# Two-layer cross attention on one core: the order in which SyncE issues the first row copies, the second block's loads and the last weight load

## The edit

The four copies of block 0 and the four loads of block 1 are issued after `raw(5)`, ahead of `place(1)`, all copies first and then all loads. Round -1 no longer issues them. `raw(6)` moves from round -1, at (1, 4), to the start of round 0, behind the first unit's `turn`. The helpers `load` and `keep` move up unchanged.

```diff
             sp.wait_ge(s_clear, 9)
             raw(4)
             place(0)
             raw(5)
+            for t in range(TILES):
+                keep(0, t)
+            for t in range(TILES):
+                load(1, t)
             place(1)
             sp.dma_start(cols[:, BO, :], bo.rearrange("(k p) -> p k", p=P),
                          allow_slow_non_contiguous=True).then_inc(s_bo, 16)
...
             def round_(m):
                 late = m == BLOCKS
+                if m == 0:
+                    raw(6)
                 for layer in range(2):
                     for u in range(UNITS):
...
                         elif at == (0, 4):
-                            keep(m + 1, 0)
+                            if m >= 0:
+                                keep(m + 1, 0)
                         elif at == (0, 5):
-                            load(m + 2, 0)
+                            if m >= 0:
+                                load(m + 2, 0)
...
                         elif at == (1, 4):
                             if late:
                                 store(m - 2, 2)
-                            if m == -1:
-                                raw(6)
```

More of the change, by code:

```diff
@@ L382, in place @@
                     sp.dma_start(v[p0:p0 + b - a, :, s, :], src[a:b, :, h, :]).then_inc(s_place, 16)
[L384 to L392, removed]
             def load(b, t):
@@ L414, in keep @@
                 sp.dma_start(xin[:, t, :], xnew[:, t, :]).then_inc(s_xin[t], 16)
+            sp.wait_ge(s_clear, 9)
+            raw(4)
+            place(0)
+            raw(5)
+            for t in range(TILES):
+                keep(0, t)
+            for t in range(TILES):
+                load(1, t)
+            place(1)
+            sp.dma_start(cols[:, BO, :], bo.rearrange("(k p) -> p k", p=P),
+                         allow_slow_non_contiguous=True).then_inc(s_bo, 16)
+            for c, src in enumerate((lng, lnb)):
+                sp.dma_start(rows_bc[:, 1 + c, :], src.partition_broadcast(P)).then_inc(s_rows, 16)
             def store(b, t):
@@ L473, in round_ @@
                         elif at == (0, 4):
-                            keep(m + 1, 0)
+                            if m >= 0:
+                                keep(m + 1, 0)
                         elif at == (0, 5):
-                            load(m + 2, 0)
+                            if m >= 0:
+                                load(m + 2, 0)
                         elif at == (0, 6):
-                            keep(m + 1, 1)
+                            if m >= 0:
+                                keep(m + 1, 1)
                         elif at == (0, 7):
-                            load(m + 2, 1)
+                            if m >= 0:
+                                load(m + 2, 1)
                             store(m - 2, 1)
                         elif at == (1, 0):
-                            keep(m + 1, 2)
+                            if m >= 0:
+                                keep(m + 1, 2)
                             if m >= 0:
@@ L486, in round_ @@
                         elif at == (1, 1):
-                            load(m + 2, 2)
+                            if m >= 0:
+                                load(m + 2, 2)
                             if not late:
@@ L490, in round_ @@
                         elif at == (1, 2):
-                            keep(m + 1, 3)
+                            if m >= 0:
+                                keep(m + 1, 3)
                         elif at == (1, 3):
-                            load(m + 2, 3)
+                            if m >= 0:
+                                load(m + 2, 3)
                             if m >= 0:
```

## The program it belongs to

```python
def layer0(x, xf):                        # B=4, T=2048, N=77, D=512
    xn = layernorm(x, gamma_x, beta_x)
    fn = layernorm(xf, gamma_f, beta_f)
    q, k, v = (heads(a) for a in (xn @ Wq, fn @ Wk, fn @ Wv))
    w = softmax(einsum('bthd,bnhd->btnh', q, k) / sqrt(32), axis=2)
    return x + einsum('btnh,bnhd->bthd', w, v).reshape(B, T, D)

def layer1(x, kv):
    Q, K, V = (heads(a @ W.T + b) for a, (W, b) in zip((x, kv, kv), split(W_qkv, b_qkv)))
    attn = softmax(einsum('bhqd,bhkd->bhqk', Q, K) / sqrt(32))
    y = merge(einsum('bhqk,bhkd->bhqd', attn, V)) @ W_o.T + b_o + x
    return (y - mean(y)) / sqrt(var(y) + 1e-5) * ln_gamma + ln_beta
```

## Baseline

| what | value |
|---|---|
| median of three runs | 1133.63 us (1130.73 to 1137.61) |
| time of the profiled execution | 1132.53 us |
| its span in the profile | 1130.8 us |
| TensorE matmul busy, share of the span | 1018.9 us, 90% |
| VectorE, GpSimd, ScalarE busy | 893.6, 722.8, 632.5 us |
| turning DMA (`probT<-part`), median from issue to landing | 2.7 us, 512 of them |
| TensorE busy, 88 to 96 us | 0.00 us |
| granted TensorE clock, 88 to 96 us | 0.50 |
| TensorE busy, 120 to 130 us | 10.00 us |

### Profiler output for the unedited kernel

The page is one execution under the profiler, slowest core; times in us unless marked ns, Lnnn a source line. Parts: engine busy times, 40 slices in busy tenths (PEclk is TensorE's granted clock), DMA queues, the critical chain, the costliest instruction groups (busy, mean ns, idle before and its releaser), DMA issues.

```text
span 1130.8 us, 27304 instructions
## 1 busy us (share of the span) xinstructions
PE 1018.9 (90%) x10256; PEld 808.1 (71%) x10256; DVE 893.6 (79%) x1860; ACT 632.5 (56%) x991; POOL 722.8 (64%) x977
## 2 busy tenths in 40 slices
PE   5983989999899999999899999999999999998975
PEld 4772767777677777777777777777777777776764
DVE  5855578888878888888888888888888888888675
ACT  3534355656555655656565656566566656565442
POOL 4205355686758577685768586776767685867664
PEclk9976899999989999999999999999999999999888
DMA  7637367575756778585766677584757587565533
GB/s 258 205 91 158 102 135 145 101 172 102 160 122 144 139 139 168 107 167 99 165 127 160 123 158 147 117 163 108 176 110 164 112 170 136 120 127 99 112 81 85
DMA packets 394403, 154.75 MB, mean 137 GB/s; under 512 B 362733, under 2 KB 363245, under 8 KB 394273
## 3 DMA queue, kind: packets, MB, share of 16 engines
q1 hardware_dynamic: 394273, 153.02, 64.0%
HBM read 29.69 MB, written 21.32 MB: 45 GB/s over the span
## 4 chain that ended last, share of the span: by engine, by line
PE 67%; DVE 10%; DMA 7%; ACT 5%; issue 4%; POOL 3%; SPq 2%; POOLq 0%; DVEq 0%; ACTq 0%
PE misc L673 33%; PE misc L784 14%; PE heads_out L824 9%; PE scores L806 7%; DMA probT<-part 5%; PE misc L770 4%; DVE prob L1145 2%; ACT part L942 1%; DVE top L1137 1%; DVE xT L1117 1%; DMA xin<-xnew 1%; DVE zc L1107 1%; DVE stat L1122 1%; ACT xT L925 1%; ACT prob L943 1%
## 5 line engine op out<-in xcount | busy, mean ns | idle before, releaser
L596 POOL TENSOR_TENSOR part<-prob,part 128x616 f16<-128x616 f32 x256 | 337.4, 1318 | 299.6 <-ACT prob L943 286.0
L673 PE MATMUL misc<-xT,w_q 128*128 128x512 f32 x1536 | 402.1, 408 | 4.0 <-DVE xT L1117 3.9
L673 PEld LDWEIGHTS misc<-xT,w_q 128*128 128x128 f32 x1536 | 280.6, 191 | 74.2 <-DVE xT L1117 4.9
L942 ACT ACTIVATE part<-prob 128x616 f16<-128x616 f32 x256 | 182.7, 714 | 194.8 <-DVE prob L1145 142.2
L824 PEld LDWEIGHTS heads_out<-v_now,probT 128*128 128x128 f16 x3840 | 161.9, 99 | 118.3 <-issue 75.6
L824 PE MATMUL heads_out<-v_now,probT 128*128 128x66 f16 (+1 forms) x3840 | 190.5, 203 | 57.9 <-DMA probT<-part 28.8
L784 PE MATMUL misc<-w_o,cT 128*128 128x512 f32 x768 | 208.8, 412 | 16.8 <-DVE xT L1117 9.2
L1145 DVE TENSOR_TENSOR prob<-scores,top 128x616 f32<-128x616 f32 x256 | 203.4, 795 | 8.3 <-POOL part L596 3.7
L923 ACT ACTIVATE q_all<-misc,cols 128x512 f16<-128x512 f32 x128 | 88.1, 688 | 209.2 <-PE misc L673 209.2
L1137 DVE TENSOR_REDUCE top<-scores 128x8 f32<-128x616 f32 x256 | 199.3, 779 | 0.9 <-PE scores L806 0.9
L943 ACT ACTIVATE prob<-prob 128x616 f32<-128x616 f32 x256 | 180.1, 703 | 0.0
(11 more groups left out here) (89 smaller groups left out, 911.3 us busy)
## 6 DMA issues: line engine op xcount, KB each, us to landing
xnew<-x SPq DMA_DIRECT2D x64, 256.0 KB, 3.0
xin<-xnew SPq DMA_DIRECT2D x64, 256.0 KB, 2.6
result<-zc SPq DMA_DIRECT2D x64, 256.0 KB, 3.3
probT<-part SPq DMA_TRANSPOSE x512, 2.7
value_images<-v_now SPq DMA_DIRECT2D x2, 1584.0 KB, 7.9
v_now<-value_images SPq DMA_DIRECT2D x8, 396.0 KB, 3.6
x<-w_turned SPq DMA_DIRECT2D x3, 1024.0 KB, 6.7
k_now<-k_all SPq DMA_DIRECT2D x32, 38.5 KB, 2.2
```

The costliest lines, as they stand in the source:

```text
L596: pool.tensor_tensor(by_heads(parts[LO][u % 2][:, 0:UK]), by_rows(prob[u % 2]), by_heads(parts[HI][u % 2][:, 0:UK]), ALU.subtract).then_in ...
L673: mm = pe.matmul(dst, w[a][:, k, g * P:(g + 1) * P], act[b][:, k, :], start=(n == 0), stop=(n == 3 * KC - 1))
L942: act.activation(by_heads(parts[HI][u % 2][:, 0:UK]), by_rows(p), ACT.Exp).then_inc(s_phigh, 1)
```

## On the chip

The kernel now needs 0.68% less time.

The change took 1127.1 us (median of seven runs, 1124.84 to 1128.54) against 1134.23 us for the kernel before beside it (seven runs): a ratio of 0.9932, with a 95% interval from 0.9910 to 0.9954, some 7 us. The profiled execution took 1124.84 us, with a span of 1123.1 us against 1130.8.

The account below looks back on a forecast made before the run. SyncE's issue order was taken to bound the kernel between 76 and 98 us. About 8 us gained at the first product, some 2 perhaps given back, 7 counted as kept: 1126.5 us, range 1119.5 to 1133.

Parts of the forecast that it names:

- The first turning waits for the numerators alone.: Before the first product with the values: with copies, loads and weight load gone, the low half can be issued near 86.4 us.
- The first product with the values then starts about 8 us earlier.: On TensorE: the first turning's low half lands near 90.3 us instead of 98.31, so the product starts about 8 us earlier.
- That the weight load, too, had to leave the stretch ahead of the turning: In SyncE's queue before the first turning: the last weight load, ending at 91.04 us, was counted among what delayed it.
- Some 2 us of the 8 may go back: At the second unit's turning: sharing the DMA engines with the 1 MB weight load may cost some 2 us.
- I count 7 us as kept, for from 120 us on TensorE is busy throughout and merely starts its work earlier.: For the whole kernel: 7 us of the earlier start stay, as TensorE is busy throughout from 120 us on.
- What was moved should cost nothing.: Ahead of a placement: SyncE's 10.9 us wait up to 61.33 us has room for eight issues and a 3.6 us landing.
- The way to the other side: At the second placement: the loads' waits hold it to about 68 us, the gain is gone, time about 1137 us.

## Looking back

### Why the prediction came true, and which terms were off

The main cause is SyncE's order of issue. Before the change, four row copies and the four loads that wait for them stood ahead of the first turning DMA of the softmax's numerators; the loads waited 9.5 us in all, and TensorE did nothing from 88 to 96 us. The whole gain comes from moving these eight, copies first; the weight load's move, the third part of the change, took about half of it back on the chip where both were timed. With copies and loads alone moved ahead of the second value placement the kernel took 1125.70 us against 1136.61 (ratio 0.9908, interval 0.9877 to 0.9939); with the weight load alone moved, 1135.83 against 1137.29 (0.9992, 0.9965 to 1.0019). The change itself, on the chip of the first of these pairs, took 1132.82 us (0.9951, 0.9928 to 0.9975), on average 5.4 us more than the copies and loads alone. The forecast was 1126.5 us and the change, when first timed, took 1127.1, a ratio of 0.9932 (0.9910 to 0.9954). The mechanism was right; that the total came so near is in part luck, as the terms show.

- **"The first turning waits for the numerators alone."** Right. Its high half was issued at 83.96 us instead of 91.08, its low half as soon as GpSimd had the low part, at 85.96 us. That copies and loads were in the way by their waits in turn, and not only by their place, is shown by the run that left them there but issued all copies before all loads: the wait fell from 9.5 to 1.8 us and the time to a ratio of 0.9947 (0.9919 to 0.9975). Their place counted as well, since moving them ahead gave 0.9879 (0.9837 to 0.9922) beside the same kernel before.
- **"The first product with the values then starts about 8 us earlier."** Mis-sized: 9.8 us (98.45 to 88.69). The sum let a turning land its median 2.7 us after its issue had ended, with 1.2 us for the issue on top; the median counts from the issue's start, and the low half, issued at 85.96 us, had landed by 88.69.
- **That the weight load, too, had to leave the stretch ahead of the turning.** Not borne out. With only copies and loads moved it was still issued 2.9 us ahead of the turning, and the first product started at 89.48 us, against 88.69 with the change.
- **"Some 2 us of the 8 may go back" to the weight load**, by the second unit's turning, which now runs beside it. The mechanism was right, the size too small: 3.8 us. The second product followed the first by 6.67 us, before by 2.88. With the weight load moved behind the fifth unit it followed by 3.2 us. Before the change a turning beside that load took 5.41 us; issued right behind it, 6.59. In whole runs the move cost 5.4 us on average (about 2.5 to 8.3), of which the profiles show 1.3 us at the first store; where the rest arises stays open.
- **"I count 7 us as kept, for from 120 us on TensorE is busy throughout and merely starts its work earlier."** The total came out near by terms that offset each other. At the first projection (the matmuls for the next block's queries) 5.6 us were gained. Then the projection ran in 3.02 us in place of 5.46, at a granted clock of 1.00 in place of 0.50, and a later one in 3.03 in place of 4.18; by the first store the gain stood at 9.5 us, and 7.7 us of it were left at the end. The forecast had no such term. It does not come from moving copies and loads: with these alone moved, the projection took 5.46 us in both profiles, though it started 9.0 us earlier than before in the first of them; in the two of the change it took 3.02 and 3.03. It may go with the weight load's place, which no run singles out. Nor was TensorE busy throughout: before the change it was busy for 63.4 of the 68 us from 268 to 336 us.
- **"What was moved should cost nothing."** Right: the second placement started at 60.52 us, before at 61.39. The forecast had given the eight issues and one landing of 3.6 us the 10.9 us that SyncE waited there. The room was narrower than said, since the loads waited 6.0 us for the copies; but SyncE was 8.4 us early at the first turning, so a small slip would have been hidden.
- **The way to the other side**, in which the loads' waits hold back the second placement to 68 us, did not happen.

The Trainium skill, "DMA: Bandwidth & Descriptors", section "Anatomy of one DMA — SWDGE (gpsimd) path", says, in a part on DMAs that GpSimd issues, that DMA engines do not wait on semaphores; a wait is made by the sequencer that issues. The trace of the kernel before agrees for SyncE: it stood still in the four waits, up to 3.0 us each, and turnings whose data lay ready were not issued. The same page, section "Queues, rings and completion order", says that each DMA engine takes descriptors in the order of its ring. That fits 6.59 us from issue to landing for a turning issued right behind a 1 MB load, against 2.73 us from issue to first product for one issued ahead of it; no run here shows the order within a ring itself.

### What to carry to other kernels

Where one engine issues all DMAs, look for the first DMA that a compute engine stands idle for, and read which waits stand ahead of it in program order; issue pairs of "copy, then load over it" as all copies and then all loads, in a stretch in which the queue waits anyway. A bulk load that nobody needs soon is best put neither right ahead of nor right behind a small transfer that is waited for. Right ahead of the turning the 1 MB load cost the first product 2.7 us, right behind it the second product 3.8 us. Issued 2.9 us ahead it had all but landed when the half that is waited for was issued, and behind the fifth unit's turning TensorE waited 0.51 us: both kernels ran at a ratio of 0.9879, the whole change at 0.9932. When a change has several parts, time each alone: one part here worked against the others.

### What the runs showed of the hardware that was not expected

The same instructions in the same order ended 8.6 us apart in two profiles of the change, with the first store at 206.3 and 206.4 us: a single round took 67.1 us in one and 63.5 us in the other, with a granted clock of 0.66 against 1.00 in 300 to 310 us. The drop of the clock came after TensorE had stood idle 3.19 us for a turning, 1.67 us in the other profile, and the twelve matmuls behind the product that had waited took 4.95 us in place of 3.02. Twelve runs of the change on one chip lay between 1125.32 and 1135.10 us, and that scatter is as large as the whole gain. The first projection after the first products (107.49 us in the change), which follows small matmuls with gaps between them, ran at the lower level of TensorE's clock (1.2 GHz) in some kernels (5.46 us) and at the higher (2.4 GHz) in others (3.02 us); which it would be did not follow from how early it started (104.11 us and 5.46; 107.49 us and 3.02; 113.08 us and 5.46). It was the same in both profiles of a kernel that was profiled twice: 3.02 and 3.03 us in the change, 5.46 and 5.46 with copies and loads alone moved.
